# Adapter scores made a second time as keys by queries, with the row maximum folded into the product

## The edit

The adapter's half of a batch (now units 0 to 3, before self attention in units 4 to 7) makes its scores queries by keys for the maximum alone. The 32 maxima of a row are kept, split into two float16 parts (one sixteenth of it rounded, and the rest), turned by one 128x128 transpose, copied to SBUF and laid by four DMAs into rows 48 and 49 of each 64-row half of the transposed query stack; the adapter key stack holds -16 and -1 in those rows. A second product of 50 rows, keys by queries, then gives the score less its maximum, already turned, in the BP banks; ScalarE's copy out of PSUM becomes the exponential. The adapter's subtraction, its exponential in SBUF and its transposes are gone. To make room for the round trip of the maxima, the exponentials and turned probabilities run five units behind the scores instead of one and the reading of the values six instead of two; the normalisation, the output projection and the router move by half a step, the half turns of the key and adapter stacks to other units, and the pipeline of VectorE, GpSimd and the DMA queue has five steps behind the first instead of four.

```diff
+            mxa = sb("mxa", [P, 2, 16], F32, part)
+            mwide = sb("mwide", [P, P], F16, part)
+            mparts = mwide[:, 0:64].rearrange("p (e a t) -> p e a t", e=2, a=2)
+            mT = [sb(f"mT{i}", [64, P], F16, part) for i in range(2)]
...
             def pair_of(at, u, lag):
-                return (at(2), u - lag) if u >= lag else (at(3), u - lag + NU)
+                d = u - lag
+                return at(2 - d // NU), d % NU
...
+                    if b := at(2):
+                        settle(sp, vaug_set)
+                        sp.wait_ge(mT_out, b.at(1, 1))
+                        for n in range(4):
+                            row = 64 * (n // 2) + 48 + n % 2
+                            sp.dma_start(stT[b.p][0][row:row + 1, :, :], mT[b.p][16 * n:16 * n + 16, :])\
+                                .then_inc(m_in[b.p], 16)
...
+                for n, v in enumerate((-16.0, -1.0)):
+                    nc.gpsimd.memset(stack[2][:, :, 3, n:n + 1], v).then_inc(stack_set, 1)
...
                 def exps(b, n):
-                    if n < 8:
-                        act.wait_ge(sub_pool, b.at(8, n + 1))
-                    else:
-                        act.wait_ge(sub_dve, b.at(8, n - 7))
+                    act.wait_ge(sub_pool, b.at(8, n + 1))
...
                     nc.scalar.activation(pT[n % 4][:].rearrange("p h q -> p (h q)"), bank[BP[n % 2]][:],
+                                         ACT.Copy if n < 8 else ACT.Exp).then_inc(t_out, 1)
...
                 def adapter_max(b, u):
-                    groups = (2 * u, 2 * u + 1)
                     dve.wait_ge(s_done, b.at(NG, 2 * u + 2))
-                    s = [bank[BS[e]][:].rearrange("p (h k) -> p h k", h=4) for e in range(2)]
-                    for n in groups:
-                        nc.vector.tensor_reduce(mx4[n % 4][:], s[n % 2], AX, ALU.max).then_inc(s_max2, 1)
-                    for n in groups:
-                        wait(dve, t_done, b.at(NG, n - 3))
-                        dve.wait_ge(s_max2, b.at(8, n - 7))
-                        nc.vector.tensor_tensor(sm4[n % 4][:], s[n % 2],
-                                                bc(mx4[n % 4][:].rearrange("p (h a) -> p h a", a=1), [P, 4, P]),
-                                                ALU.subtract).then_inc(sub_dve, 1)
+                    for e in range(2):
+                        nc.vector.tensor_reduce(mxa[:, e, 4 * u:4 * u + 4],
+                                                bank[BS[e]][:].rearrange("p (h k) -> p h k", h=4), AX, ALU.max)\
+                            .then_inc(a_max, 1)
+
+                def split_max(b):
+                    wait(dve, mT_done, b.at(1))
+                    dve.wait_ge(a_max, b.at(8, 8))
+                    nc.vector.tensor_scalar(mparts[:, :, 0, :], mxa[:], 1.0 / 16, None, ALU.mult).then_inc(m_parts, 1)
+                    dve.wait_ge(m_parts, b.at(2, 1))
+                    nc.vector.scalar_tensor_tensor(mparts[:, :, 1, :], mparts[:, :, 0, :], -16.0, mxa[:],
+                                                   ALU.mult, ALU.add).then_inc(m_parts, 1)
...
                         if b1:
-                            (self_max if u < 4 else adapter_max)(b1, u)
-                        if u < 4 and b2:
-                            norm(b2, u)
+                            adapter_max(b1, u) if u < 4 else self_max(b1, u - 4)
+                        if u >= 4 and b2:
+                            norm(b2, u - 4)
...
+                        if u == 5 and b0:
+                            copy_stack(b0, 0, tq_done)
...
+                def turned_scores(b, m):
+                    if m == 4:
+                        pe.wait_ge(m_in[b.p], b.turn(64, 64))
+                    pe.wait_ge(t_out, b.at(NG, 2 * m))
+                    for j in range(4):
+                        for e in range(2):
+                            rows = rows_of(e, 50)
+                            ins = nc.tensor.matmul(bank[BP[e]][:, j * P:(j + 1) * P], stT[b.p][2][rows, 4 * (m % 4) + j, :],
+                                                   stT[b.p][0][rows, 4 * (m % 4) + j, :], start=True, stop=True)
+                            if j == 3:
+                                ins.then_inc(t_done, 1)
+
+                def turn_max(b, b2):
+                    pe.wait_ge(m_parts, b.at(2, 2))
+                    if b2:
+                        pe.wait_ge(o_out, b2.at(4, 3))
+                    nc.tensor.transpose(bank16(BO[0], F16)[:, 4 * P:5 * P], mwide[:], ident_h[:]).then_inc(mT_done, 1)
...
                     if u == 5 and b0:
-                        pe.wait_ge(st_dve, b0.at(3, 1))
+                        pe.wait_ge(st_act, b0.at(3, 1))
+                        turn_half(b0, 0, 1, g1, tq_done)
...
+                    if u == 6 and b0:
+                        pe.wait_ge(st_act, b0.at(3, 2))
                         project(g1, ctxp[b0.p], 2, av_done)
...
                     if u == 5 and b0:
+                        pe.wait_ge(st_dve, b0.at(3, 1))
+                        turn_half(b0, 2, 0, g1, ta_done)
...
-                        b, m = pair_of(at, u, 1)
-                        if b:
+                        b, m = pair_of(at, u, 5)
+                        if b and m < 4:
                             turn_probs(b, 2 * m)
                             turn_probs(b, 2 * m + 1)
+                        elif b:
+                            turned_scores(b, m)
                         general_late(at, u)
-                        b, m = pair_of(at, u, 2)
+                        b, m = pair_of(at, u, 6)
```

More of the change, by code:

```diff
@@ L945, in step @@
                         wait(sp, ctx_split, b.at(1))
[L946 to L951, removed]
+                        sp.dma_start(ctxf[:], ctxT_in[bass.ds(b.at(1), 1), :, :].rearrange("a (k p) m -> p (a k) m", p=P))\
                             .then_inc(s_in[b.p], 16)
@@ L972, in step @@
                             .then_inc(w_loaded, 16)
-                run_steps(sp, 4, step)
+                        settle(sp, vaug_set)
+                        wait(sp, s_free, b.at(8, -8))
+                        sp.dma_start(amask[b.p][:], amaskT[bass.ds(b.at(1), 1), :, :].rearrange("a q k -> (a q) k"))\
+                            .then_inc(mask_in[b.p], 16)
+                run_steps(sp, 5, step)
                 for i in range(2):
@@ L1042, in step @@
                 def step(at):
-                    following, b0, b1, b2, b3 = at(0), at(1), at(2), at(3), at(4)
+                    following, b0, b1, b2, b3, b4 = (at(k) for k in range(6))
                     for u in range(NU):
+                        if b3 and u == 0:
+                            gate_half(b3, 1)
+                        if b0 and u == 0:
+                            split_ctx(b0)
                         if b0 and u == 1:
@@ L1071, in _ @@
                 pool.wait_ge(tanh_done, 1)
-                run_steps(pool, 4, step, begin=1)
+                run_steps(pool, 5, step, begin=1)
             @block.scalar
@@ L1104, in copy_v @@
                     act.wait_ge(done, b.at(1, 1))
-                    wait(act, pv_done, b.at(NG, -NG))
+                    wait(act, pv_done, b.at(NG, 8 * j - NG - 8))
                     nc.scalar.activation(vaug[b.p][j][:, :, 0:HD],
@@ L1120, in copy_stack @@
                     act.wait_ge(turned, b.at(2, half + 1))
-                    wait(act, s_done, b.at(NG, -NG))
+                    if j == 1:
+                        wait(act, s_done, b.at(NG, -NG))
+                    else:
+                        wait(act, t_done, b.at(NG, -NG - 4))
                     nc.scalar.activation(stT[b.p][j][:, 8 * half:8 * half + 8, :].rearrange("p k t -> p (k t)"),
-                                         bank16(BGEN[half], F16), ACT.Copy).then_inc(st_act, 1)
+                                         bank16(BGEN[0 if j == 1 else 1], F16), ACT.Copy).then_inc(st_act, 1)
                 def step(at):
-                    following, b0, b2, b3, b4 = at(0), at(1), at(3), at(4), at(5)
+                    following, b0, b1, b2, b3, b4 = (at(k) for k in range(6))
                     for u in range(NU):
-                        b, m = pair_of(at, u, 1)
-                        if b:
+                        b, m = pair_of(at, u, 5)
+                        if u == 6 and b1:
+                            act.wait_ge(mT_done, b1.at(1, 1))
+                            wait(act, m_in[b1.p], b1.turn(64))
+                            nc.scalar.activation(mT[b1.p][:], bank16(BO[0], F16)[0:64, 4 * P:5 * P], ACT.Copy)\
+                                .then_inc(mT_out, 1)
+                        if b and m < 4:
                             exps(b, 2 * m)
@@ L1132, in step @@
                         if u == 0 and b0:
-                            act.wait_ge(s_in[b0.p], b0.turn(32, 32))
+                            act.wait_ge(s_in[b0.p], b0.turn(16, 16))
                             wait(act, av_done, b0.at(1, -1))
```

(102 more changed lines are left out.)

176 lines of the change are left out of this document (81 added, 95 removed).

## What the kernel has to compute

```python
q = split_heads(hidden_states @ Wq, q_len)           # 32 heads of 16
k = split_heads(hidden_states @ Wk, q_len)
v = split_heads(hidden_states @ Wv, q_len)
q = q * cos + _rotate_half(q) * sin
k = k * cos + _rotate_half(k) * sin
scores = jnp.einsum('bhqd,bhkd->bhqk', q, k) * inv_sqrt_d + attention_mask
w = softmax(scores)
attn_output = jnp.einsum('bhqk,bhkd->bhqd', w, v)
a_k = split_heads(adapter @ Wk, adapter_len)         # adapter: the 128 context rows of the batch
a_v = split_heads(adapter @ Wv, adapter_len)
a_scores = jnp.einsum('bhqd,bhkd->bhqk', q, a_k) * inv_sqrt_d
a_scores = jnp.tanh(gate) * softmax(a_scores)
attn_output = attn_output + jnp.einsum('bhqk,bhkd->bhqd', a_scores, a_v)
return attn_output @ Wo
```

## Baseline

| | |
|---|---|
| time, median of 3 runs | 1087.47 us (1087.4 to 1088.26) |
| profiled execution | 1090.66 us, its span 1088.8 us |
| mean granted TensorE clock | 0.939 |
| PE (TensorE matmul) busy | 906.6 us, 83% |
| DVE (VectorE) busy | 821.6 us, 75% |
| ACT (ScalarE) busy | 733.3 us, 67% |
| POOL (GpSimd) busy | 537.5 us, 49% |

### Profiler output for the unedited kernel

How to read it: one execution, slowest core, us unless ns; L and a number is a source line. 1 busy time by engine, 2 the same in 40 slices (tenths; PEclk the granted TensorE clock), 3 DMA queues, 4 the chain that set the end, 5 groups by cost and what they waited for, 6 DMA issues and landing times. The chain is left out here.

```text
span 1088.8 us, 25498 instructions
## 1 busy us (share of the span) xinstructions
PE 906.6 (83%) x8692; PEld 565.5 (52%) x8716; DVE 821.6 (75%) x1595; ACT 733.3 (67%) x1286; POOL 537.5 (49%) x613
## 2 busy tenths in 40 slices
PE   5676779999967999999999999999999999734920
PEld 3443334444433666666666666666666666414710
DVE  5899798888842788878888787888788879645526
ACT  6786856767724887877787787878878778602610
POOL 2452580000035685577558557755855773314750
PEclk9878999999989999999999999999999999955975
DMA  9963020000009101110110111011011100044659
GB/s 323 371 213 107 1 78 0 0 0 0 1 19 339 46 14 33 35 46 14 43 34 22 31 34 43 12 41 34 22 31 34 44 3 23 11 153 145 207 233 383
DMA packets 54449, 87.71 MB, mean 81 GB/s; under 512 B 5104, under 2 KB 27632, under 8 KB 53360
## 3 DMA queue, kind: packets, MB, share of 16 engines
q1 hardware_dynamic: 48240, 70.09, 18.7%
q0 software_dynamic: 3840, 12.59, 3.4%
q10 hardware_dynamic: 2304, 4.20, 1.0%
HBM read 59.06 MB, written 27.79 MB: 80 GB/s over the span
## 5 line engine op out<-in xcount | busy, mean ns | idle before, releaser
L1015 POOL TENSOR_TENSOR sm<-sm,mx 128x512 f32<-128x512 f32 x128 | 137.9, 1098 | 101.4 <-DVE mx L1211 95.6
L1089 ACT ACTIVATE pT<-bank 128x512 f32<-128x512 f32 x256 | 139.1, 599 | 32.9 <-PE bank L1343 31.4
L1084 ACT ACTIVATE sm<-sm 128x512 f32<-128x512 f32 x256 | 150.9, 641 | 11.1 <-POOL sm L1015 11.0
L1343 PE MATMUL bank<-ident_f,sm 128*128 128x128 f32 x1024 | 137.2, 274 | 3.1 <-ACT sm L1084 2.7
L1343 PEld LDWEIGHTS bank<-ident_f,sm 128*128 128x128 f32 x1024 | 116.3, 140 | 25.7 <-ACT sm L1084 7.7
L1206 DVE TENSOR_TENSOR sm<-bank,amask 128x512 f32<-128x512 f32 x128 | 82.3, 685 | 36.6 <-PE bank L1333 35.4
L1218 DVE TENSOR_REDUCE mx<-bank 128x4 f32<-128x512 f32 x128 | 82.2, 684 | 15.8 <-PE bank L1333 15.8
L649 POOL TENSOR_TENSOR rr<-sc,root 128x1 f32<-128x1 f32 x16 | 8.9, 553 | 163.0 <-DVE sc L751 163.0
L262 PE MATMUL bank<-attn_w,xTp 128*128 128x512 f16 x192 | 73.5, 383 | 12.6 <-ACT qkf L1100 7.8
L1356 PE MATMUL bank<-pT,vaug 128*32 128x128 f32 x2048 | 82.5, 279 | 0.0
L1222 DVE TENSOR_TENSOR sm<-bank,mx 128x512 f32<-128x512 f32 x128 | 81.7, 680 | 0.0
(11 more groups left out here) (290 smaller groups left out, 2380.6 us busy)
## 6 DMA issues: line engine op xcount, KB each, us to landing
yrows<-oad SPq DMA_DIRECT2D x32, 256.0 KB, 3.0
attn_w<-yrows SPq DMA_DIRECT2D x16, 512.0 KB, 8.8
w_raw<-experts_dram SPq DMA_DIRECT2D x16, 288.0 KB, 2.9
wsplit<-w_two SPq DMA_DIRECT2D x16, 288.0 KB, 2.1
w_all<-wsplit SPq DMA_DIRECT2D x2, 2304.0 KB, 12.2
x<-x_dram SPq DMA_DIRECT2D x16, 256.0 KB, 8.0
ctxT<-ctxT_dram SPq DMA_DIRECT2D x16, 256.0 KB, 5.5
raw<-ffn_gate_dram SPq DMA_DIRECT2D x4, 1024.0 KB, 8.4
```

The source lines that it names most:

```text
L1015: nc.gpsimd.tensor_tensor(sm4[n % 4][:], sm4[n % 4][:], bc(mx4[n % 4][:].rearrange("p (h a) -> p h a", a=1), [P, 4, P]), ALU.subtract).the ...
L1084: nc.scalar.activation(sm4[n % 4][:], sm4[n % 4][:], ACT.Exp).then_inc(exp_done, 1)
L1089: nc.scalar.activation(pT[n % 4][:].rearrange("p h q -> p (h q)"), bank[BP[n % 2]][:], ACT.Copy)\
L1343: ins = nc.tensor.transpose(bank[BP[n % 2]][:, j * P:(j + 1) * P], sm4[n % 4][:, j, :], ident_f[:])
```

## Expected

TensorE was taken to bound the kernel: 41 us less work, plus 16 us of waits and 5 us of drain, gave -20, about 1067 us; shorter queues absorbing some waits made it 1062 us, range 1042 to 1086.

## On the chip

Change in run time: +2.1%.

The kernel takes 1113.3 us (median of 5 runs, 1106.94 to 1116.18) against 1088.26 before: a ratio of 1.0213, 95% interval 1.0187 to 1.0239. It is slower by 25 us. The profiled execution is the fastest of the five, 1106.94 us with a span of 1105.2, so that its trace accounts for 16.4 us of the loss.

The account below looks back on a forecast made before the run.

Parts of the forecast that it names:

- TensorE sets the pace: In the third layer TensorE is busy 39.58 us of a 40 us stretch; the next limit lies some 18% below.
- TensorE gains 2.6 us per batch: Per batch, 32 turns (4.2 us) go and 32 products (1.6 us) and one small turn come: 41 us over 16 batches.
- Waits of 1 us per batch: In units 4 to 7 TensorE waits on the self chain and VectorE's copy for unit 5's half turns: 16 us.
- another 5 us off: Shorter VectorE and ScalarE queues absorb part of the added waits, taking the forecast from about 1067 to 1062 us.
- 18% of room on VectorE: In the third layer's 40 us stretch VectorE is busy 32.45 us against TensorE's 39.58, the next limit some 18% below.
- The drain costs 5 us: At the layer's end the last batch's probabilities run four units later, where TensorE was down to 29.95 of 40 us.
- The maxima's round trip is hidden: The maxima's round trip has about three units, over 12 us, and should be hidden.
- The way to the other side: Waits of 3 us per batch in units 4 to 6 and the longer drain: about 1099 us; chance of slower 0.12.

## Looking back

### Why the prediction was wrong

The prediction was 1062 us (1042 to 1086) with a chance of 0.84 for faster. The kernel got slower, 1113.3 us against 1088.26. The main cause is the new order of the work, not the new product. The product saves TensorE 2.5 us a batch, but in the new order TensorE loses 3.0 us a batch more than before, nearly all of it in pauses, and the end of the pipeline takes 14 us more. The largest pause, 1.3 us in every full step, is for one copy that VectorE's queue reaches too late; with that copy moved ahead of the unit's maximum and normalisation, and nothing else changed, the kernel took 1092.0 us, 21 us less. What then remains above the time before lies at the end: from the last projection to the last router product 70.2 us passed before the change, 84.3 after, and 84.2 with the copy ahead.

The step that failed is the price of the new order: waits at 1 us a batch where 3.0 were lost, and 5 us for the end where it cost 14.

**TensorE sets the pace.** Right for the kernel before: it was busy 299.80 us of 304.38 in eight batches. The step from there, that what is taken off TensorE comes off the time, failed, since the order around it was changed too.

**TensorE gains 2.6 us per batch.** Right. From start to start eight turns of probabilities take 0.97 us and eight of the second products 0.33; four groups of each, with the turn of the maxima, make 2.5 us a batch. TensorE's busy time fell by 1.46 us only, from 37.48 to 36.02, and by 1.61 with the copy ahead, because it counts about 0.9 us a batch of new pauses as busy. The Trainium skill (Perfetto Trace Analysis, Identifying the Most-Contended Engine) says that matmul busy time is not a good measure of how close TensorE is to its roofline, because pipelined instructions look smaller in the trace. Here it was no good measure of a change either, and it erred by showing too much: a matmul's record is longer than the distance to the next start (0.38 us against 0.22 for the products of a projection), and its end covers the start of a pause.

**Waits of 1 us per batch.** The place was foreseen, the half turns of unit 5 behind VectorE's copy, but the term was too small by a factor of three. The batch takes 38.54 us instead of 38.05 though 2.5 us of work are gone, so 3.0 us a batch were lost; 1.3 of them are that one wait, 0.19 the half clock, and about 0.6 a wait for VectorE's normalisation shortly ahead of it. The rest was not taken apart. Nor did shorter queues of VectorE and ScalarE absorb waits, for which the prediction took another 5 us off. It compared the averages of the engines over 40 us and saw 18% of room on VectorE. In units 4 and 5 of the changed kernel there was none: from 633.14 to 637.44 VectorE ran without a pause, and the copy, whose data were ready at 633.4, was reached at 636.76. The Trainium skill (Perfetto Trace Analysis, Optimization Strategy) says to find the gaps of the engine that is being optimized and to make what they wait for start sooner; moving one instruction did that here, for 21 us. In the profiled executions the 15 periods from the first batch's last projection to the last's account for 15.3 of the 21 (560.60 us against 545.29); the rest of it no profile shows.

**Half clock.** The prediction did not have it. The granted clock fell to 0.50 for 3.3 us behind that wait in one batch of eight. With the wait filled with small transposes the clock was 1.00 in all eight, and they took 306.81 us against 308.31: 1.5 us in all, no part of the steady loss. The other four executions of the changed kernel took 1112.01 to 1116.18 us, 5 to 9 us more than the profiled one. More such stretches could be a part of that: the profiled execution has two behind this wait in all its steps, and that of a variant with the same wait (the last batch's late products left out, 1111.02 us) three. This is only argued; the mean granted clock of the four, 0.918 to 0.925 against 0.923, does not show it.

**The drain costs 5 us.** It cost 14: 12.0 us behind the last scores and 2.1 between the last projection and them. The prediction blamed the last batch's later probabilities. They cost little or nothing: with the last batch's late second scores, exponentials and value products left out the kernel took 1111.7 us and the stretch behind the last scores 38.58, against 1113.3 and 37.85. What the half step's delay does is to put the normalisation and output projection of the batch before the last behind the last scores, in TensorE's queue ahead of the last batch's turns back; before, that projection started at 935.78, ahead of the last scores at 939.92, and after at 954.43, behind those at 944.28. With that output projection left out (on top of the copy ahead) the stretch fell from 39.16 to 33.49 us and the kernel from 1092.0 to 1086.5. The rest of the difference to 25.86 us was not taken apart; leaving the late probabilities out as well gave 32.65 us, and there TensorE waits for the router rows of the batch before the last.

**The maxima's round trip is hidden.** Right: no wait for it stands among TensorE's waits in the full steps.

**The way to the other side.** Named rightly, and with nearly the right size: waits of 3 us a batch in units 4 to 6 and a longer drain use the gain up, to 1099 us. But it had a chance of 0.12, and a drain of 5 us where 14 came.

### What to carry to other kernels

Where an engine is 98% busy under a hand-made order, price the new order, not only the work removed: go through each unit and ask when the other engines, in the order of their queues, reach the copy that it waits for. Averages over a step hide a unit in which a second engine is full. A deeper pipeline is paid once at the end, and what counted there was whose chain stands behind the last full work, not the delayed instructions themselves. And price a change on TensorE by the distances between starts: its idle time showed two thirds of the new loss here.

### What the runs showed of the hardware

In one batch of eight the granted clock of TensorE fell to 0.50 for 3.3 us behind waits of 0.53, 0.18 and 1.32 us, while waits of the same sizes in the other seven did not show such a stretch. Over all steps of the layer there were two such stretches behind the longest wait, and three in the execution of a variant with the same waits (the last batch's late products left out). With that wait filled by 21 float16 transposes, or most of it taken away by the earlier copy, the clock stayed at 1.00 in all eight batches.

A product of 50 rows costs what one of 48 or 64 does: eight of them show 0.40 us in the timeline for each, and 219 to 220 ns for one.

A matmul of 128x512 in float16 shows 0.38 us and the next starts 0.22 us after it; eight turns of 128x128 in float32 show 1.04 us and hold TensorE for 0.97. So a pause shows in the idle time by less than its length.
